# Four x tiles quantised in one round, and a mixer's first chunk issued inside the feed-forward pass

## What was changed

Rounds -4 to -1 become one round, called -4, of 4 x 256 = 1024 columns; rounds 0 to 31 keep their columns. The buffers of both parities become halves of one tensor, so that the wide round has room: its columns 0 to 1023 reach into the second half, and its eight transposed blocks fill `f_hi[0]`. So `high(0)` now waits for `gate_up` of tile 3, where it waited for that of tile 2. Layer norms of tiles 0 to 3 come first, with four sets of small values (`f_small`) for two. Every list of steps is new. In the mixer, single operations of chunk 0 (normalise, turn, old, mix, first and last column, key projection) are issued between the last steps of pass 1, through `once`, which leaves them out of their later place.

```diff
-        f_in = [sb(f"f_in{i}", [P, I + D], F32, sf) for i in range(2)]
+        f_in = sb("f_in", [P, 2 * (I + D)], F32, sf)
...
+        f_hi2 = sb("f_hi", [P, 2 * (IC + DC), P], F32R, sf)
+        f_hi = [f_hi2[:, i * (IC + DC):(i + 1) * (IC + DC), :] for i in range(2)]
...
+        def is_round(g):
+            return g == -AHEAD or 0 <= g < NT
+
+        def width(g):
+            return AHEAD * D if g < 0 else I + D if g + AHEAD < NT else I
...
+        def x_blocks(g, n, c):
+            if n < AHEAD:
+                return f_hi2[:, n * DC + c, :], f_lo2[:, n * DC + c, :]
+            return f_hi[g % 2][:, IC - 1 + c, :], f_lo[g % 2][:, IC - 1 + c, :]
...
+        def early_or_late(operation, n):
+            if n < AHEAD:
+                operation(n)
+            if n - 3 >= AHEAD:
+                operation(n - 3)
...
# feed-forward, ScalarE
             def high(g):
                 act.wait_ge(F["T"], joint(layer, g))
-                wait(act, F["dn"], base + g - 1)
-                wait(act, F["guC"], base + min(g - 1 + AHEAD, NT))
+                wait(act, F["dn"], base + max(g - 1, 0))
+                wait(act, F["guC"], base + (min(max(g - 1, 0) + AHEAD, NT) if g >= 0 else 0))
...
             def step(s):
-                normalise(s - 2)
-                high(s - 9)
-                silu(s - 6)
-                magnitude(s - 7)
+                early_or_late(normalise, s - 2)
+                high(s - 12)
+                silu(s - 9)
+                magnitude(s - 10)
...
# behind which attention steps the first steps of pass 1 stand; all engines had 36 to 42, one step each
+            ffn_at = (36, 36, 36, 36, 36, 36, 38, 39, 40, 41, 42)      # GpSimd
+            ffn_at = (35, 35, 36, 36, 37, 37, 39, 40, 40, 41)          # ScalarE
+            ffn_at = (40, 40, 40, 40, 40, 40, 40, 40, 41, 42)          # TensorE
+            ffn_at = (33, 33, 34, 34, 35, 38, 39, 40, 41, 42)          # DVE
...
# mixer, ScalarE, between the last steps of pass 1
-            mixer_at = (38, 38, 38, 38, 40)
-            for s in range(7, NT + 11):
+            mixer_at = (43, 43, 43, 43, 43)
+            for s in range(10, NT + 14):
                 ffn(s)
+                if s == 39:
+                    once(normalise, 0, 0)
+                    once(normalise, 0, 1)
+                if s == 41:
+                    once(old, 0, 0, 1)
+                    once(old, 0, 0, 0)
+                    once(old, 0, 2, 1)
+                    once(old, 0, 2, 0)
+                    once(last_column, 0, 1)
+                    once(last_column, 0, 0)
+                if s == 42:
+                    once(value_parts, 0, 1)
+                    once(value_parts, 0, 0)
...
# mixer, TensorE
-            mixer_at = (38, 38, 38, 38, 40)
+            mixer_at = (42, 42, 42, 42, 43)
+                if s == 41:
+                    once(turn, 0, 1)
+                    once(turn, 0, 0)
+                if s == 42:
+                    once(project, 0, 0, 1)
+                    once(project, 0, 0, 0)
...
# mixer, DVE
-            mixer_at = (33, 35, 36, 40)
+            mixer_at = (35, 36, 37, 43, 44)
+                if s == 42:
+                    once(mix, 0, 0, 1)
+                    once(mix, 0, 0, 0)
+                    once(mix, 0, 2, 0)
+                    once(mix, 0, 2, 1)
...
# mixer, GpSimd
-            mixer_at = (35, 36, 37, 40)
+            mixer_at = (36, 37, 38, 43)
+                if s == 40:
+                    once(first_column, 0)
...
# behind which mixer steps the first steps of pass 2 stand: GpSimd, ScalarE, TensorE, DVE
-            ffn_at = (10, 10, 10, 11, 12, 12)
+            ffn_at = (8, 8, 8, 8, 8, 9, 11, 12, 12)
-            ffn_at = (11, 11, 11, 12, 12, 13)
+            ffn_at = (9, 9, 9, 10, 10, 10, 12, 13, 13)
-            ffn_at = (13, 13, 13, 13, 13)
+            ffn_at = (13, 13, 13, 13, 13, 13, 13, 13)
-            ffn_at = (8, 9, 11, 12, 12)
+            ffn_at = (6, 6, 7, 7, 8, 11, 12, 13)
```

More of the change, by code:

```diff
@@ L159, in hybrid_kernel @@
         sf = ExitStack()
-        f_small = sb("f_small", [P, 2, 16], F32, sf)
-        f_in = [sb(f"f_in{i}", [P, I + D], F32, sf) for i in range(2)]
[L163 to L166, removed]
+        f_small = sb("f_small", [P, 4, 16], F32, sf)
+        f_in = sb("f_in", [P, 2 * (I + D)], F32, sf)
+        f_y = sb("f_y", [P, 2 * (I + D)], F32, sf)
+        f_q = sb("f_q", [P, 2 * (I + D)], F32, sf)
+        f_s = sb("f_s", [P, 2 * (HB + XB)], F32, sf)
+        f_inv = sb("f_inv", [P, AHEAD * XB], F32, sf)
         f_sg = sb("f_sg", [P, I], F32, sf)
-        f_hi = [sb(f"f_hi{i}", [P, IC + DC, P], F32R, sf) for i in range(2)]
-        f_lo = [sb(f"f_lo{i}", [P, IC + DC - 1, P], F32R, sf) for i in range(2)]
+        f_hi2 = sb("f_hi", [P, 2 * (IC + DC), P], F32R, sf)
+        f_lo2 = sb("f_lo", [P, 2 * (IC + DC - 1), P], F32R, sf)
+        f_hi = [f_hi2[:, i * (IC + DC):(i + 1) * (IC + DC), :] for i in range(2)]
+        f_lo = [f_lo2[:, i * (IC + DC - 1):(i + 1) * (IC + DC - 1), :] for i in range(2)]
         sf.close()
@@ L408, in divide @@
                 wait(pool, F["t"], joint(layer, g - 2))
-                pool.tensor_tensor(blocks(f_y[g % 2][:, c]), blocks(f_in[g % 2][:, c]),
-                                   per_block(f_inv[:, b], b.stop - b.start), ALU.mult).then_inc(F["y"], 1)
+                pool.tensor_tensor(blocks(f_y[:, c]), blocks(f_in[:, c]),
+                                   per_block(f_inv[:, 0:b.stop - b.start], b.stop - b.start), ALU.mult).then_inc(F["y"], 1)
             def scale_back(g):
-                if not -AHEAD <= g < NT:
+                if not is_round(g):
                     return
@@ L555, in _ @@
                 shift(s - 1, s - 5)
-                if s in (36, 37, 38, 39, 40, 41, 42):
-                    ffn(s - 36)
+                for k, at in enumerate(ffn_at):
+                    if s == at:
+                        ffn(k)
             def rstd(n):
@@ L630, in residual, with once @@
                 pool.tensor_tensor(x, x, m_o[:, 2 * h:2 * h + 2, :].rearrange("p i d -> p (i d)"), ALU.add).then_inc(MH["res"][h], 1)
+            done = set()
+            def once(operation, *which):
+                if (operation, which) not in done:
+                    done.add((operation, which))
+                    operation(*which)
             def mix_step(s):
-                first_column(s - 3)
+                once(first_column, s - 3)
                 shift(s - 2)
@@ L643, in mix_step @@
                 weigh_value(s - 4, 0)
-            mixer_at = (35, 36, 37, 40)
-            for s in range(7, NT + 11):
+            mixer_at = (36, 37, 38, 43)
+            for s in range(11, NT + 14):
                 ffn(s)
+                if s == 40:
+                    once(first_column, 0)
                 for k, at in enumerate(mixer_at):
@@ L658, in _ @@
                         ffn(k)
-            for s in range(len(ffn_at), NT + 11):
+            for s in range(len(ffn_at), NT + 14):
                 ffn(s)
@@ L684, in magnitude @@
                 wait(act, F["q"], joint(layer, g - 1))
[L685 removed]
+                act.activation(m_banks[:, 0:width(g)], f_y[:, c], ACT.Abs, scale=ROUND_SCALE).then_inc(F["m"], 1)
             def high(g):
[L688 removed]
+                if not is_round(g):
                     return
                 act.wait_ge(F["T"], joint(layer, g))
[L691 to L692 removed]
+                wait(act, F["dn"], base + max(g - 1, 0))
+                wait(act, F["guC"], base + (min(max(g - 1, 0) + AHEAD, NT) if g >= 0 else 0))
                 if g < 0:
[L694 removed]
+                    act.activation(f_hi2[:, 0:AHEAD * DC, :], t_banks, ACT.Copy).then_inc(F["hi"], 1)
                 elif g + AHEAD < NT:
@@ L902, in copy_out, with once @@
                                ACT.Copy).then_inc(MH["oc"][h], 1)
+            done = set()
+            def once(operation, *which):
+                if (operation, which) not in done:
+                    done.add((operation, which))
+                    operation(*which)
             def mix_step(s):
[L905 to L908, removed]
+                once(last_column, s - 4, 1)
+                once(value_parts, s - 4, 1)
+                once(value_parts, s - 4, 0)
+                once(normalise, s - 3, 0)
                 copy_value(s - 5, 0)
                 copy_out(s - 6, 1)
-                normalise(s - 3, 1)
+                once(normalise, s - 3, 1)
                 exp_key(s - 4, 0)
@@ L915, in mix_step @@
                 exp_gate(s - 4, 0)
-                old(s - 3, 0, 1)
+                once(old, s - 3, 0, 1)
                 gate_plus_one(s - 4, 0)
                 exp_gate(s - 4, 1)
-                old(s - 3, 0, 0)
+                once(old, s - 3, 0, 0)
                 gate_plus_one(s - 4, 1)
-                old(s - 3, 2, 1)
+                once(old, s - 3, 2, 1)
                 copy_value(s - 4, 1)
-                last_column(s - 3, 0)
```

(79 more changed lines are left out.)

78 lines of the change are left out of this document (42 added, 36 removed).

## The program it belongs to

```python
x = x + attention(layernorm(x), Wq, Wk, Wv, Wo, last_k_init, last_v_init)   # 16 heads, window of 64 keys
x = x + ffn(layernorm(x), w_gate, w_up, w_down)
x = x + mixer(layernorm(x), time_decay, mixes, Wk, Wv, Wr, Wo, ln_g, ln_b)
x = x + ffn(layernorm(x), w_gate, w_up, w_down)                            # the same weights again

def fp4_quant_dequant(x):            # blocks of 16 along the last dimension
    scale = max(max(abs(xb)) / 6, 1e-12)
    return nearest(xb / scale, [0, .5, 1, 1.5, 2, 3, 4, 6]) * sign * scale

def ffn(x):                          # 256 -> 704 -> 256, weights quantised too
    xq = fp4_quant_dequant(x)
    h = silu(xq @ wq_gate.T) * (xq @ wq_up.T)
    return fp4_quant_dequant(h) @ wq_down.T

def mixer(x):                        # one scan over time for each of 256 channels
    last = shift_by_one(x)
    k, v, r = ((x * mix + last * (1 - mix)) @ W.T for mix, W in ...)
    den = den * td + exp(k);  num = num * td + exp(k) * v
    return (sigmoid(r) * num / den) @ Wo.T
```

## The kernel as it stood

| | before |
|---|---|
| time, median of 3 (lowest to highest) | 985.14 us (981.9 to 985.29) |
| the profiled execution: its time, its span | 984.82 us, 983.0 us |
| busy: TensorE (PE), DVE, ScalarE (ACT), GpSimd (POOL) | 91%, 84%, 55%, 57% |
| the chain that ended last, by engine | PE 74%, DVE 9%, POOL 6%, issue 5%, ACT 4% |
| mean granted TensorE clock over the execution | 0.964 of full speed |
| PE busy, 340 to 350 and 350 to 360 us, with the granted clock | 7.47 us at 0.67, 7.09 us at 0.68 |
| PE busy and DVE busy, 420 to 440 us (steady pass 1) | 20.00 us, 19.47 us |
| transposes of successive rounds in steady pass 1 begin at | 395.41, 402.29, 409.18 us |

### Its profile

The page is one execution under the profiler, slowest core; times in us unless marked ns, Lnnn a source line. Parts: engine busy times, 40 slices in busy tenths (PEclk is TensorE's granted clock), DMA queues, the critical chain, the costliest instruction groups (busy, mean ns, idle before and its releaser), DMA issues.

```text
span 983.0 us, 21543 instructions
## 1 busy us (share of the span) xinstructions
PE 897.8 (91%) x7942; PEld 735.2 (75%) x7942; DVE 823.9 (84%) x1402; ACT 540.8 (55%) x900; POOL 556.6 (57%) x755
## 2 busy tenths in 40 slices
PE   3799999999999777999999968999967799999998
PEld 2678888878888666989889865445536698988887
DVE  5578787877777749999999867999994999999986
ACT  2477777766766644444444447677833445444432
POOL 4435654522120247777777543578777777777753
PEclk8799999999999989999999998999987999999999
DMA  9100000000000000000000000000000000000001
GB/s 292 59 2 2 2 2 3 2 2 2 2 3 2 2 1 1 1 1 1 1 1 1 1 1 1 0 1 0 1 0 1 6 17 22 18 21 22 17 23 33
DMA packets 14630, 14.16 MB, mean 14 GB/s; under 512 B 2498, under 2 KB 14272, under 8 KB 14528
## 3 DMA queue, kind: packets, MB, share of 16 engines
q1 hardware_dynamic: 14528, 12.79, 4.2%
HBM read 8.59 MB, written 4.19 MB: 13 GB/s over the span
## 4 chain that ended last, share of the span: by engine, by line
PE 74%; DVE 9%; POOL 6%; issue 5%; ACT 4%; DMA 1%; DVEq 0%; SPq 0%; ACTq 0%; POOLq 0%
PE psum L258 16%; PE psum L260 14%; PE psum L259 14%; PE psum L1167 6%; PE psum L1244 6%; PE psum L966 5%; PE psum L1149 4%; PE psum L1128 3%; PE psum L1112 2%; POOL f_y L409 1%; POOL f_q L417 1%; DVE a_VB L1481 1%; ACT m_old L857 1%; PE psum L1179 1%; PE psum L1026 1%
## 5 line engine op out<-in xcount | busy, mean ns | idle before, releaser
L258 PE MATMUL psum<-guT_hi,f_hi 128*128 128x512 f32 (+1 forms) x384 | 156.3, 407 | 16.4 <-DVE f_lo L1311 13.5
L409 POOL TENSOR_TENSOR f_y<-f_in,f_inv 128x960 f32<-128x960 f32 (+2 forms) x72 | 118.5, 1645 | 57.7 <-DVE f_inv L1351 57.7
L260 PE MATMUL psum<-guT_hi,f_lo 128*128 128x512 f32 (+1 forms) x384 | 145.7, 379 | 0.0
L259 PE MATMUL psum<-guT_lo,f_hi 128*128 128x512 f32 (+1 forms) x384 | 145.6, 379 | 0.0
L417 POOL TENSOR_TENSOR f_q<-f_q,f_s 128x960 f32<-128x960 f32 (+2 forms) x72 | 118.5, 1646 | 5.0 <-DVE f_q L1367 5.0
L696 ACT ACTIVATE f_hi<-psum 128x1024 fp32r<-128x1024 f32 x56 | 57.5, 1026 | 89.0 <-PE psum L966 89.0
L674 ACT ACTIVATE f_in<-xres,f_small 128x256 f32<-128x256 f32 x64 | 38.5, 601 | 121.3 <-POOL f_small L393 121.3
L258 PEld LDWEIGHTS psum<-guT_hi,f_hi 128*128 128x128 f32 x384 | 73.0, 190 | 38.1 <-DVE f_lo L1311 21.0
L1487 DVE TENSOR_REDUCE a_max<-psum 128x4 f32<-128x512 f32 x128 | 84.6, 683 | 17.9 <-PE psum L1128 17.9
L786 ACT ACTIVATE a_E<-a_E 128x512 f32<-128x512 f32 x128 | 76.9, 627 | 37.0 <-DVE a_E L1496 36.5
L258 PE MATMUL psum<-dnT_hi,f_hi 128*128 128x256 f32 x320 | 92.1, 288 | 3.8 <-DVE xres L1395 3.8
(11 more groups left out here) (212 smaller groups left out, 2617.6 us busy)
## 6 DMA issues: line engine op xcount, KB each, us to landing
xres<-in_L_attn_a_x_dram SPq DMA_DIRECT2D x8, 512.0 KB, 6.1
out_dram<-xres SPq DMA_DIRECT2D x32, 128.0 KB, 1.7
dn_nat<-in_L_ffn_w_down_dram SPq DMA_DIRECT2D x1, 704.0 KB, 9.7
gu_nat<-in_L_ffn_w_gate_dram SPq DMA_DIRECT2D x1, 640.0 KB, 7.1
gu_nat<-in_L_ffn_w_up_dram SPq DMA_DIRECT2D x1, 640.0 KB, 8.1
aq_nat<-in_L_attn_a_Wq_dram SPq DMA_DIRECT2D x1, 256.0 KB, 3.8
ak_nat<-in_L_attn_a_Wk_dram SPq DMA_DIRECT2D x1, 256.0 KB, 4.4
av_nat<-in_L_attn_a_Wv_dram SPq DMA_DIRECT2D x1, 256.0 KB, 4.7
```

Source lines behind the costliest of these rows:

```text
L258: pe.matmul(dst, lhs[0], rhs[0], start=first, stop=False)
L259: pe.matmul(dst, lhs[0], rhs[1], start=False, stop=False)
L260: return pe.matmul(dst, lhs[1], rhs[0], start=False, stop=last)
L409: pool.tensor_tensor(blocks(f_y[g % 2][:, c]), blocks(f_in[g % 2][:, c]), per_block(f_inv[:, b], b.stop - b.start), ALU.mult).then_inc(F[" ...
```

## A guess before measuring

TensorE was taken to set the feed-forward pace at about 6.9 us a tile, DVE nearly as full. From 985.1 us: 0 in pass 1, 1 off in pass 2, 3 off in the mixer, given as about 981.5 us, range 975 to 987.5.

## On the chip

Change in run time: +1.3%.

| | before | after |
|---|---|---|
| time, median | 983.86 us (4 runs, 981.9 to 985.29) | 997.21 us (4 runs, 993.2 to 999.62) |
| ratio to before | | 1.0133, 95% interval 1.0092 to 1.0174 |
| the profiled execution: its time, its span | 984.82 us, 983.0 us | 999.62 us, 997.8 us |
| mean granted TensorE clock | 0.964 | 0.956 |

The account below looks back on a forecast made before the run.

Parts of the forecast that it names:

- The change leaves that cycle alone, so only the seams count: Feed-forward passes: the cycle of about 6.9 us a tile stays; only attention to pass 1, pass 1 to mixer, mixer to pass 2 matter.
- `gate_up(0)` 1 us later in pass 1, net 0: Start of pass 1: first matmuls wait for the wide round and come 1 us later; net effect on the pass 0.
- The last narrow round leaves the way of the first full one, 0.7 us: Start of a pass: without that narrow round, 0.59 us of GpSimd behind f_y and about 0.7 us until DVE continues go.
- `high(0)` mostly hides behind DVE: Start of a pass: `high(0)` now waits for `gate_up(3)`, about 2.5 us of matmuls, mostly hidden behind DVE.
- `gate_up(0)` at its old time in pass 2, and 1 us gained: Start of pass 2: first matmuls start no later than before, and the pass gains 1 us net.
- The mixer's chain 3 us earlier: Pass 1 to mixer: chunk 0 prepared and its key projected before the last `down` bring the chain 2 to 4 us, say 3, earlier.
- The opposite case: Wide round delays each pass's start by 3 us, mixer operations the last rounds by 2 us: 989 us; slower had chance 0.19.

## Review

### Why the prediction was wrong

**Main cause.** The changed kernel took 997.21 us against 983.86 us (ratio 1.0133) because its lists of steps put small layer-norm operations of the next stage where the running stage, on engines that work in order, has to stand for them. With ScalarE's first norms of pass 1 one step later in attention and the norms of pass 2 spread over more mixer steps, and nothing else changed, it took 983.32 us, a ratio of 0.9995 (0.9982 to 1.0008): the whole loss is gone. That kernel is called the repaired one below. Where operations are compared between kernels, the difference of up to 1.4 us that their executions have before any change acts is taken off.

**"The change leaves that cycle alone, so only the seams count": this step failed.** The prediction counted seams from where TensorE starts to idle in the kernel before (about 340 us in the first), and put what happens inside attention and the mixer at nothing. It never asked what the operations that move there wait for. Two groups of them wait for, or hold up, the stage they were put into:

- In attention ScalarE's first norm moved from behind step 38 to behind step 36. It needs a value from GpSimd (rstd), which waits for attention's last value copy. ScalarE stood 6.1 us, and attention fell 7.1 us back at one tile. One step later the wait was gone and the time 989.57 us (1.0068): half of the loss. The wait on the value copy stood in code that the diff only touches at its buffers' indices, and it could have been read there.
- In the mixer GpSimd's norms of tiles 0 to 2 moved together behind step 8 (before: one behind each of 10 and 11, two behind 12). They took 7.3 us in front of m_w, the product that frees the buffer of DVE's next reciprocal, and DVE stood 2.9 us. With three norms in one step that wait was 2.9 us in three kernels, with two 1.4 us in one, with a single one at most 0.4 us. Spreading GpSimd's norms alone, on top of the first repair, gave 986.54 us (1.0020), with ScalarE's fourth norm a step later too it was 983.32 us.

**"`gate_up(0)` 1 us later in pass 1, net 0": the start was about right, the net too kind.** `gate_up(0)` is the first group of matmuls of a pass. In the repaired kernel it came 1.4 us later than before. Tile 3's product (silu(gate) * up, on DVE) came 2.2 us later there; in three more kernels that are the same program up to that point it was 1.0, 1.2 and 4.7 us. So there was a loss each time, and its size went with TensorE's clock.

**"The last narrow round leaves the way of the first full one, 0.7 us": it came at full clock.** In pass 2 of the repaired kernel, at a granted clock of 1.00, DVE went on 1.0 us after GpSimd's division, where it was 1.8 us before, and from tile 0's product to tile 2's it took 9.2 instead of 10.3 us. In pass 1 of the changed kernel, at 0.50, tile 1's product was late and stood in the way, and DVE went on after 2.5 us.

**"`high(0)` mostly hides behind DVE": a miss by size.** `high(0)`, ScalarE's part of tile 0's h, now waits for tile 3's matmuls, `gate_up(3)`. From tile 2's product to tile 3's in pass 2 the repaired kernel took 8.66 us, where it was 7.59 us before, which takes back the whole 1.1 us just told. With the wide round's blocks kept in another place, so that `high(0)` waits for tile 2's matmuls again, it took 7.90 us; so the wait is 0.7 us of it. In pass 2 of the changed kernel it took 10.26 us, as `gate_up(3)` fell into a stretch with a granted clock of 0.53.

**"`gate_up(0)` at its old time in pass 2, and 1 us gained": the sum came out, but by luck.** Counted from the mixer's last chunk, the repaired kernel's `gate_up(0)` of pass 2 came 1.6 us later than in the kernel before. From tile 0's product to tile 3's it took as long as before (17.84 and 17.85 us), by the two paragraphs above. Yet tile 0's product came 1.0 us earlier: `gate_up(0)` had run at a granted clock of 0.64 to 0.79 in the kernel before, and ran at 1.00 in the repaired one; the transposes of a narrow round that had stood between its matmuls, 0.3 us, are gone too. In two kernels where the clock fell to 0.5 there, tile 0's product came 0.2 and 0.4 us later instead. So the 1 us went with the clock for the most part, and did not come where the prediction had it.

**"The mixer's chain 3 us earlier": this step failed too.** Behind the end of pass 1 the mixer's first m_kv (exp(k) * v of chunk 0) did come 2.6 us earlier (7.0 us for 9.6 us), near what was forecast. But the key projections now stood in front of the last `down`, so the end of pass 1 came 1.6 us later, which the prediction had left out of the sum. The 1.0 us that was left was gone two chunks on. With the mixer's first chunk placed as before the kernel took 981.17 us (0.9982), with the placement 981.87 us (0.9991), which can't be told apart.

**The opposite case** (989 us) had named operations that hold up others by being in order on their engines, but gave it 2 us and looked for it at the end of pass 1. There it was 1.6 us, about as said; what decided was about 7 us in attention and 6 us in the mixer and behind it. The forecast's sum has a slip as well: 985.1 - 0 - 1 - 3 is 981.1 us, not 981.5 us, which changes no judgement here.

What is left of the wide round without the stalls, with its blocks kept elsewhere and the mixer placed as before, is a small gain: 0.9982 (0.9966 to 0.9999), near the lower end of what can be measured. It need not come from the seams. In the steady part of both passes the changed kernels took 6.85 to 6.87 us a tile, the kernel before 6.90 us. Over 28 tiles a pass that is an estimated 1 us a pass, about the whole gain; the prediction had left that cycle alone, and no run here separates why it got shorter.

### What to carry to other kernels

When steps of the next stage are woven into the one that runs, follow the waits of each moved operation, through the other engine that feeds it, to the last thing of the running stage that it needs: a 0.6 us norm behind the wrong step cost 7 us. An engine with much idle time (GpSimd was 57% busy) still can't take a block of small operations in front of one that another engine waits for: with one norm per step VectorE stood at most 0.4 us, with three in a row 2.9 us. And look for such a stall in the stage that receives the operations, not only in the seam that they are meant to shorten.

### What the runs showed of the hardware

GpSimd's small operations took 2.8 to 6.7 times as long while VectorE ran its scans: the last one-column operation of a norm took 0.27 us at 316.87 us and 1.80 us at 698.79 us, next to scans of 1.2 us each, and again 1.81 us with the norms spread. Two of the slow ones in the changed kernel end with a scan each (at 700.6 and 701.8 us). It goes the other way too: in the kernel before, a scan that began at 689.22 us beside a GpSimd multiplication (688.25 to 690.36 us) took 2.22 us (VectorE, then GpSimd):

```profile
689.22 2.22 DVE L1606 TENSOR_TENSOR_SCAN m_num<-td,m_kv 128x512 f32<-128x512 f32 x1
...
688.25 2.11 POOL L623 TENSOR_TENSOR m_w<-m_num,m_rec 128x512 f32<-128x512 f32 x1 [1.62 <-issue]
```

The Trainium skill, page "SBUF — State Buffer", section "SBUF: two separate sides", says that the pair of ports which VectorE and GpSimd share is held for a whole instruction, also by a VectorE operation with two SBUF inputs against a GpSimd one that reads SBUF. These traces agree, by the numbers just given. So a norm on GpSimd took 1.3 us (at 316 us) or 3.8 us (at 688 us), by what VectorE did beside it.

The cost of one and the same wait went with TensorE's clock: in the five kernels that have it, `high(0)` stood 1.83 to 1.88 us for `gate_up(3)` in six passes, at a granted clock of 1.00, and 3.41 to 3.45 us in four, at 0.50 to 0.53.
